# Two-layer decoder on eight cores: a unit of cross-attention in another order, its maxima as whole-array products

### What is the reference?

```python
q_hk = (hidden_q @ Wq.T).reshape(b, s, H, K)                    # H = 16 heads, s = 100 tokens
q_big = jnp.einsum('bshk,hkq->bshq', q_hk, w_kc_q)
kv_rope = kv_c * cos[None] + _rotate_half(kv_c) * sin[None]     # 1444 keys of 64
q_r = jnp.einsum('bshq,hqr->bhsr', q_big, W_qr)
k_r = jnp.einsum('bld,hdr->bhlr', kv_rope, W_kr)
attn = jax.nn.softmax(jnp.einsum('bhsr,bhlr->bhsl', q_r, k_r), axis=-1)
ctx_c = jnp.einsum('bhsl,bld->bhsd', attn, kv_rope)
ctx_lat = jnp.einsum('bhsd,hkd->bshk', ctx_c, w_kc_kv)
out = ctx_lat.reshape(b, s, H * K) @ Wo.T
```

### What does the change do?

A maximum's two products take all 128 rows of the array, the stacked halves `q_hl` against the doubled keys, instead of 64 rows each (`q_hl` and `q_odd`). So they wait for the low half of the query too. The queries have three buffers instead of two, and the query of unit U+2 is made in step 3 instead of 4. The maxima stand in pairs in steps 5 (of the unit two ahead), 0 and 2, behind the chunks, where there were one, two, one and two of them in steps 0 to 3. The row of maxima goes from step 5 to step 4, the sums from 3 to 4, the context copy from within step 5 to its end, and the keys of the next slot from a slot's third unit to its first. In the front part, the filler count of two stages grows (`quant_x` 3 to 5, `low1` 3 to 4), and VectorE's part of the head preparation comes one preparation point later. The renames of `i % 2` to `i % 3` in the query copies are left out below.

```diff
@@ -272,9 +272,9 @@
         keyrot = sb("keyrot", [KP, NCH, LAT])
         keyT_hi = [b.bitcast(F16)[:, 0:NKEY] for b in hid_room]
 
-        q_hl = [sb(f"q_hl{i}", [P, UQ], F16) for i in range(2)]
-        q_hm = [sb(f"q_hm{i}", [LAT + 1, UQ], F16) for i in range(2)]
-        q_odd = [sb(f"q_odd{i}", [P, HU], F16) for i in range(2)]
+        q_hl = [sb(f"q_hl{i}", [P, UQ], F16) for i in range(3)]
+        q_hm = [sb(f"q_hm{i}", [LAT + 1, UQ], F16) for i in range(3)]
+        q_odd = [sb(f"q_odd{i}", [P, HU], F16) for i in range(3)]
         pmax = sb("pmax", [T, UH, NPIECE])
         umax = sb("umax", [T, UH], F16)
...
@@ -402,7 +402,7 @@
 
 
 
-        FILL = {"x0_pause": 1, "oT1": 1, "ln3": 1, "normed": 2, "quant_x": 3, "quant_xT": 1, "qkv1": 1, "rope": 2, "low1": 3,
+        FILL = {"x0_pause": 1, "oT1": 1, "ln3": 1, "normed": 2, "quant_x": 5, "quant_xT": 1, "qkv1": 1, "rope": 2, "low1": 4,
                 "qT1": 1, "kT1": 1, "kT1_pause": 4, ("a1", 0, "scores"): 2, ("a1", 0, "turn"): 2, ("a1", 1, "scores"): 2,
                 "quant_o": 3, "out_a1": 2}
         FILL_NORM = 6
...
@@ -444,63 +444,59 @@
         EARLY_HEADS = HX // 2 // UNITS * (UNITS - 1)
 
 
-
         MAXIMA = UH // 2 * NPIECE
-        MAX_AT = (0, 1, 3, 4, MAXIMA, MAXIMA, MAXIMA)
-
         def maxima_of(U, lo, hi):
             return [("max", U, k) for k in range(lo, hi)]
 
-        KEYS_AT = (0, 2, 4)
+        KEYS_AT = (1, 3, 4)
         FFN = [("gate", 0), ("up", 0), ("gate", 1), ("up", 1)]
 
+        def two_maxima(U, n):
+            return maxima_of(U, 2 * n, 2 * n + 2) if U < NU else []
+
         def between(U, p):
-
 
             uses = []
             j, u = divmod(U, UNITS)
-            if U + 1 < NU:
-                uses += [maxima_of(U + 1, k, k + 1) for k in range(MAX_AT[p], MAX_AT[p + 1])]
+            if u == 0 and p in KEYS_AT and j < SLOTS - 1:
+                uses.append(("keys", j + 1, KEYS_AT.index(p)))
             if u == 1 and j > 0 and p == 1:
-                uses.append([("flip", j - 1, 0)])
+                uses.append(("flip", j - 1, 0))
             if u == 1 and 0 < j < SLOTS - 1 and 1 < p <= 1 + len(FFN):
-                uses.append([(FFN[p - 2][0], j - 1, FFN[p - 2][1])])
+                uses.append((FFN[p - 2][0], j - 1, FFN[p - 2][1]))
             if u == 2 and 0 < j < SLOTS - 1 and p == 1:
-                uses.append([("down", j - 1, 0)])
-            if u == UNITS - 2 and p in KEYS_AT and j < SLOTS - 1:
-                uses.append([("keys", j + 1, KEYS_AT.index(p))])
-            if p == 0 and u == UNITS - 2 and j + 1 < SLOTS:
-                uses.append([("turn", j + 1, 0)])
+                uses.append(("down", j - 1, 0))
+            if u == UNITS - 2 and p == 0 and j + 1 < SLOTS:
+                uses.append(("turn", j + 1, 0))
             return uses
 
         def unit_items(g):
+
 
 
             U, p = divmod(g, PAIRS)
             j, u = divmod(U, UNITS)
-            uses = between(U, p)
             chunks = [("chunk", n, 0) for n in (2 * g + 2, 2 * g + 3) if n < NU * NCH]
-            late = [("out_begin", j, 0)] if g == NPAIR - 1 else []
+            pairs = [("pair", g - 1, 0), ("pair", g, 0)]
+            if p == 0:
+                items = chunks + two_maxima(U + 1, 1)
+            elif p == 1:
+                items = chunks + pairs
+            elif p == 2:
+                items = chunks + two_maxima(U + 1, 2)
+            elif p == 3:
+                items = chunks + ([("query", U + 2, 0)] if U + 2 < NU else []) + pairs
+            elif p == 4:
+                items = chunks[:1] + ([("row", U + 1, 0)] if U + 1 < NU else []) + chunks[1:]
+                items += [("sums", U - 1, 0)] if U >= 1 else []
+            else:
+                items = chunks + two_maxima(U + 2, 0) + pairs
+                items += [("out", j - 1, 0)] if u == 0 and j > 0 else []
+                items += [("context", U, 0)]
+            items += between(U, p)
+            items += [("out_begin", j, 0)] if g == NPAIR - 1 else []
             if g in ROTATE_STEPS:
-                late.append(("rotate", 0, HALF * 4 + ROTATE_STEPS.index(g)))
-            everything = [use for group in uses for use in group]
-            pairs = [("pair", g - 1, 0), ("pair", g, 0)] if p % 2 else []
-            if p < PAIRS - 1:
-                maxima = [use for group in uses for use in group if use[0] == "max"]
-                first, second, rest = maxima[:1], maxima[1:], [use for group in uses for use in group if use[0] != "max"]
-                if p == 0:
-                    items = first + chunks + second
-                else:
-                    items = chunks[:1] + first + second + chunks[1:] + pairs
-                items += [("sums", U - 1, 0)] if p == 3 and U >= 1 else []
-                items += rest
-                items += [("query", U + 2, 0)] if p == PAIRS - 2 and U + 2 < NU else []
-                items += late
-            else:
-                items = [("row", U + 1, 0)] if U + 1 < NU else []
-                items += pairs
-                items += [("out", j - 1, 0)] if u == 0 and j > 0 else []
-                items += chunks[:1] + [("context", U, 0)] + chunks[1:] + everything + late
+                items.append(("rotate", 0, HALF * 4 + ROTATE_STEPS.index(g)))
             if j > 0 and (u, p) in NORM_AT and (j < SLOTS - 1 or NORM_AT[u, p].startswith("ln5")):
                 items.append((NORM_AT[u, p], j - 1, 0))
             return items
...
@@ -514,7 +510,7 @@
             ends = [("front_end", j, 0) for j in range(SLOTS)]
             return ends[:1] + [("turn", 0, 0)] + late + [("query", 0, 0)] + ends[1:] \
                 + maxima_of(0, 0, MAXIMA) + [("row", 0, 0), ("query", 1, 0)] \
-                + [("chunk", 0, 0), ("chunk", 1, 0)]
+                + [("chunk", 0, 0), ("chunk", 1, 0)] + two_maxima(1, 0)
 
         def tail():
...
@@ -895,8 +891,8 @@
                     pe.wait_ge(sem("chunk_exp"), n - len(SCORE) + 1)
                 K, at = chunk_keys(c), chunk_at(c)
                 out = psum[0:K, SCORE[n % len(SCORE)], 0:UQ]
-                mm(out, keyT_hi[j][:, at:at + K], q_hl[U % 2][:], True, False)
-                mm(out, keyT_lo[j][:, at:at + K], q_hm[U % 2][:], False, True).then_inc(sem("chunk_scores"), 1)
+                mm(out, keyT_hi[j][:, at:at + K], q_hl[U % 3][:], True, False)
+                mm(out, keyT_lo[j][:, at:at + K], q_hm[U % 3][:], False, True).then_inc(sem("chunk_scores"), 1)
 
             def value_pair(g):
...
@@ -965,14 +961,14 @@
 
                         j = i // UNITS
                         if k == 0:
-                            pe.wait_ge(sem("q_high"), i + 1)
+                            released(pe, ("query", i, 0))
                             if i % UNITS == 0 and j > 0:
                                 pe.wait_ge(sem("key_twice"), 16 * NPIECE * j)
                         heads, piece = k // NPIECE, k % NPIECE
                         lo, hi = chunk_at(piece * CPIECE), chunk_at((piece + 1) * CPIECE)
-                        for s, q in enumerate((q_hl, q_odd)):
-                            rows = slice(s * LAT, (s + 1) * LAT)
-                            last = mm(out[0:T, s, 0:hi - lo], q[i % 2][rows, heads * T:(heads + 1) * T], keyT_hi[j][rows, lo:hi])
+                        for s in range(2):
+                            at = (s * UH // 2 + heads) * T
+                            last = mm(out[0:T, s, 0:hi - lo], q_hl[i % 3][:, at:at + T], keyT_hi[j][:, lo:hi])
                         last.then_inc(sem("work_ready"), 1)
                         if i == 0:
                             fill(FILL_MAX)
...
@@ -1182,7 +1178,9 @@
                         exp_chunk(i)
                     elif what == "context":
                         act.wait_ge(sem("pairs_used"), (i + 1) * PAIRS)
-                        u = i % UNITS
+                        j, u = divmod(i, UNITS)
+                        if u == 0 and j > 0:
+                            act.wait_ge(sem("work_ready"), numbers[("out", j - 1, 0)] + 1)
                         run(ctxn[u // 2][:, u % 2 * HU:(u % 2 + 1) * HU], psum[:, ACC, 0:HU]).then_inc(sem("context_copied"), 1)
                     elif what in ("ln5_end", "final_end"):
...
@@ -1527,13 +1525,14 @@
                 front(j, stage)
                 if (stage, j) == (ROUND_AT, 0):
                     round_weights()
-                if (stage, j) in PREPARE:
-                    prepare_head(PREPARE[stage, j])
+                if PREPARE.get((stage, j), 0) > 0:
+                    prepare_head(PREPARE[stage, j] - 1)
                 if (stage, j) in EARLY_KEYS:
                     k = EARLY_KEYS[stage, j]
                     lower_keys(0, k, early_bank(k)).then_inc(sem("early_low"), 1)
                 if (stage, j) == ("hid_a", SLOTS - 1):
                     ones_row(0)
+            prepare_head(3 * HX - 1)
             walk(ITEMS)
 
         @block.gpsimd
```

(16 more changed lines are left out.)

### What does the profiler show before the change?

One profiled execution on the slowest core, in us unless ns is written; L12 is line 12 of the kernel. 1 busy time (PEld: TensorE's weight loads), 2 busy tenths in 40 slices (PEclk: granted clock), 3 DMA queues, 4 the chain that ended last, 5 costly groups with the idle time before them and its releaser, 6 DMA issues.

```text
span 515.8 us, 10819 instructions; the slowest of 8 cores (511.3 to 515.8 us)
## 1 busy us (share of the span) xinstructions
PE 480.1 (93%) x4180; PEld 334.6 (65%) x4180; DVE 343.5 (67%) x647; ACT 228.1 (44%) x630; POOL 286.8 (56%) x285
## 2 busy tenths in 40 slices
PE   8989899898899999888999999999999999999995
PEld 6866568876777777665556556765567655655574
DVE  1676767467437998788678877668856588676142
ACT  2623443124434566522555554536545355455411
POOL 9154511125157667320888997529866188687601
PEclk9999999999789999999999999999999999999999
DMA  7970000005412222300000000000000000000000
GB/s 205 287 181 1 1 1 1 1 2 159 148 37 72 72 74 72 119 1 1 2 1 11 6 1 1 1 11 15 0 1 3 5 20 1 0 2 1 2 1 17
DMA packets 13933, 19.88 MB, mean 39 GB/s; under 512 B 2571, under 2 KB 10024, under 8 KB 13882
## 3 DMA queue, kind: packets, MB, share of 16 engines
q1 hardware_dynamic: 13882, 19.18, 13.1%
HBM read 18.20 MB, written 0.41 MB: 36 GB/s over the span
## 4 chain that ended last, share of the span: by engine, by line
PE 69%; DVE 14%; ACT 7%; issue 4%; POOL 3%; DMA 2%; SPq 0%; ACTq 0%; POOLq 0%; DVEq 0%
PE psum L644 65%; DVE pmax L1501 4%; PE psum L748 2%; ACT prob_ring L1040 2%; POOL scores L1662 1%; DVE xf_tok L1268 1%; PE psum L690 1%; DMA prob_ring<-in_head_w 1%; DMA ident_sb<-in_ident 1%; ACT probsT L1040 1%; DVE stat L1260 1%; PE psum L841 1%; DVE kblock L1443 1%; ACT hid L1040 1%; ACT parts L1040 0%
## 5 line engine op out<-in xcount | busy, mean ns | idle before, releaser
L1040 ACT ACTIVATE prob_ring<-psum 120x400 f32<-120x400 f32 (+2 forms) x224 | 101.1, 466 | 137.0 <-PE psum L644 134.0
L1662 POOL TENSOR_TENSOR scores<-scores,prob_ring 120x800 f32<-120x800 f32 x63 | 119.3, 1893 | 19.3 <-ACT prob_ring L1040 13.5
L1501 DVE TENSOR_REDUCE pmax<-psum 100x2 f32<-100x960 f32 (+1 forms) x96 | 107.8, 1155 | 19.9 <-PE psum L644 19.7
L644 PE MATMUL psum<-prob_ring,ctx_tok 120*64 120x200 f32 (+1 forms) x768 | 75.6, 339 | 0.0
L644 PE MATMUL psum<-q_hl,hid 128*120 128x400 f16 (+1 forms) x192 | 69.7, 363 | 3.2 <-ACT q_hm L1040 1.1
L644 PEld LDWEIGHTS psum<-prob_ring,ctx_tok 120*64 120x64 f32 (+1 forms) x768 | 50.8, 136 | 18.6 <-issue 7.1
L644 PEld LDWEIGHTS psum<-q_hl,hid 128*120 128x120 f16 (+1 forms) x192 | 25.2, 131 | 42.9 <-issue 22.7
L644 PE MATMUL psum<-ones,ident_b 128*128 128x256 bf16 x360 | 52.9, 280 | 0.0
L644 PE MATMUL psum<-q_hm,kblock 65*121 65x400 f16 (+1 forms) x144 | 48.1, 334 | 0.0
L1662 POOL TENSOR_TENSOR scores<-prob_ring 121x800 f32<-121x800 f32 x16 | 30.1, 1882 | 24.6 <-ACT prob_ring L1040 24.2
L644 PE MATMUL psum<-hid,q_hl 64*100 64x480 f16 (+1 forms) x96 | 35.2, 392 | 5.9 <-DVE pmax L1501 2.6
(11 more groups left out here) (197 smaller groups left out, 915.5 us busy)
## 6 DMA issues: line engine op xcount, KB each, us to landing
prob_ring<-in_head_w SPq DMA_DIRECT2D x16, 288.0 KB, 2.8
f_W<-in_L_ffn_W SPq DMA_DIRECT2D x2, 1024.0 KB, 11.4
prob_ring<-in_head_w SPq DMA_DIRECT2D x16, 96.0 KB, 2.8
ctx_tok<-in_ctx SPq DMA_DIRECT2D x4, 360.0 KB
a_weights<-in_a_weights SPq DMA_DIRECT2D x2, 512.0 KB, 5.3
prob_ring<-in_head_w SPq DMA_DIRECT2D x16, 64.0 KB, 3.3
f_W<-in_L_ffn_w_gate SPq DMA_DIRECT2D x2, 512.0 KB, 4.5
a_weights<-in_L_ffn_w_up SPq DMA_DIRECT2D x2, 512.0 KB, 4.6
```

The source lines that it names most:

```text
L644: return nc.tensor.matmul(out, lhsT, rhs, start=start, stop=stop)
L1040: return nc.scalar.activation(out, in_, func, **kw)
L1501: V.tensor_reduce(pmax[:, heads:UH:UH // 2, piece:piece + 1], w[0:T, :, 0:chunk_at((piece + 1) * CPIECE) - chunk_at(piece * CPIECE)], AX.X ...
L1662: G.tensor_tensor(psums[0:K, :, :], old[0:K, :, :], prob[g % 4][0:K, :, :], ALU.add)\
```

### What were the times without the change?

| what | value |
|---|---|
| time, median of 3 runs | 518.47 us |
| the profiled execution's own time | 517.58 us |
| its span (slowest core, core 1) | 515.8 us |
| spans of the eight cores | 511.3 (core 7) to 515.8 us (core 1) |
| mean granted TensorE clock | 0.988 (core 1) to 0.999 (core 7) |
| busy: PE, DVE, ACT, POOL | 480.1, 343.5, 228.1, 286.8 us |
| chain that ended last | PE 69%, DVE 14%, ACT 7%, issue 4% |

### What was expected?

TensorE was taken to set the pace in the long cross-attention part, at 15.45 us a unit. 518.5 less 7 us of waiting and 2 us in the front part gave 509.5 us, between 501 and 518.

### Faster or slower?

The kernel now needs 2.6% more time.

The changed kernel takes 534.91 us (median of 4 runs, 531.34 to 536.41) against 517.99 us before (median of 4 runs). The ratio on record, over runs in the fast state alone, is 1.0256, with a 95% interval of 1.0191 to 1.0322; the quotient of the two medians would be 1.033. The changed kernel is slower clear of the noise, though the interval does not settle whether by more than 2%. The prediction was 509.5 us with a range to 518.

The account below looks back on a forecast made before the run.

Parts of the forecast that it names:

- The new product form costs TensorE nothing: Cross-attention maxima: whole-array products give and cost nothing, about 2.4 us of TensorE a unit in either form.
- The banks are free when they are wanted: Cross-attention units: maxima two at a time in three steps, another step's work between, find their PSUM banks free.
- The strongest way to the other side: Maxima pair holding four of five banks waits for the sums' reciprocal, 0.8 us in each of 16 units: 524 us.
- Half of the 14 us of waiting comes back, 7 us: Cross-attention units: TensorE waits about 0.9 us a unit, 14 us in all; the new order saves about 7 us.
- The front part gives 2 us: Ahead of the units: fillers may spare some cores the clock dip, VectorE stops waiting for head weights; together about 2 us.

Follow-up runs that it names:

- the last two experiments: Changed kernel with split rows and sums in step 3: 521.95 us, 1.0038 times before; kernel before with whole-array maxima alone: 524.65 us, 1.0057 times before.

### Why was the prediction wrong?

In the fourteen units from GpSimd's first total of the probabilities to its fifteenth (a unit is four heads of one slot) the loss has two causes: the whole-array form of the maxima, and the place of the sums. With the maxima's products put back to split rows and the sums put back to step 3, all else kept, these units fall from a median of 229.0 us to 217.8 us, below the 220.9 us of before, and the kernel from 1.0256 times the time of before to 1.0038 times (1.0001 to 1.0074). That is not the whole loss: on the slowest cores 10.5 of 18.7 us lay ahead of the units, and with both causes undone the first total still comes at up to 263.5 us, after 255.9 before. The units, now shorter than before, make up for that.

Core 1 in these units (a fall is 3 to 4 us at the lower clock level; a longer stretch counts as two):

| kernel | fourteen units | TensorE busy | TensorE idle | falls of the clock |
|---|---|---|---|---|
| before | 220.9 us | 213.9 us | 7.0 us | 0 |
| before, with whole-array maxima | 223.8 us | 215.9 us | 7.9 us | 0 |
| changed | 229.0 us | 217.5 us | 11.5 us | 2 |
| changed, with split rows | 221.5 us | 208.0 us | 13.5 us | 0 |
| changed, with the sums in step 3 | 222.1 us | 211.9 us | 10.2 us | 0 |
| changed, with both | 217.6 us | 206.7 us | 10.9 us | 2 |

- **"The new product form costs TensorE nothing": wrong, the first of three steps that failed.** The prediction averaged lone maxima (0.45 us split, 0.40 whole) and adjacent ones to 2.4 us a unit for either form. The new order has adjacent ones alone, and it is there that split rows are best: two products on 64 rows each run side by side, so that a pair of maxima holds the engine for 0.54 us, against 0.81 us in the whole-array form. With what entering and leaving the split form costs, 0.14 us remain for each pair, three pairs in a unit, 42 in fourteen units: an estimated 5.9 us. With only this undone the units took 221.6 us (median) instead of 229.0. On cores with equally many falls of the clock it is 224.7 instead of 229.0 us (two) and 226.3 instead of 230.7 (three): 4.3 or 4.4 us, and the rest is falls that most cores then did not have. In the old order, where half of the groups are lone, the same form added 2.9 us to the units and made the kernel 1.0057 times as long.
- The Trainium skill, TensorEngine Tiling (Array Packing), section Key Properties, says both things: tiles run independently and in parallel, and a change of the tiling mode drains TensorE. The trace agrees: the halves start at the same 294.20 us, and the step from a score product to a split maximum is 0.27 us, to a whole-array one 0.18 us.
- **"The banks are free when they are wanted": wrong, the second.** The sums moved to step 4, next to the pair of maxima of step 5, which needs four of the five banks. The second maximum waited for VectorE's reciprocal (5.0 us in 7 places) and, in the first unit of a slot, whose keys now stand there too, for reciprocal, multiplication and keys in a row (3.7 us in 2 places, the longest 2.0 us). Behind a wait of 1.95 us the granted clock fell to its lower level: the same values of two chunk pairs took 2.88 us on one core and 1.57 us on another that had not fallen. With the sums alone put back to step 3 the units took 222.0 us, at a clock of 1.00 on all cores. TensorE still waited some 10 us there, but for at most 1.2 us at a time: the long waits and all falls had gone. The falls are an estimated 3.2 of these 7 us (two a core, 1.6 us each); TensorE's idle time fell by 1.3 us, and what made up the rest was not traced.
- The strongest way to the other side had named this wait: 0.8 us in each of 16 units, 524 us. The mechanism was right; it stood in 9 places, not 16, and its price was as much the clock behind it as the wait. What was missing on top was the price of the form.
- VectorE's multiplication of the context by the reciprocal took 0.37 to 1.76 us; in the longest wait on the slowest core it took 1.40 us (322.13 to 323.53), and ended some 0.2 us after the additions that GpSimd made from 319.36 to 323.30. The Trainium skill, SBUF — State Buffer, section Who interferes with whom, says that an operation of VectorE with two inputs in SBUF and one of GpSimd that reads it keep each other out for a whole instruction. The durations fit this; that it is the cause is not shown, since no run here took GpSimd's addition away.
- **"Half of the 14 us of waiting comes back, 7 us": the third, wrong in its size and in its mechanism.** The 14 us were what remained of a unit behind estimated work. In the fourteen units of the kernel before TensorE was idle for 7.0 us, so there was half as much to win, and in every form of the new order it was idle for longer, 10.2 to 13.5 us. With the two costs out, the new order does have 3.1 us less in the units than before (217.8 against 220.9), but from less busy time (206.7 against 213.9 us on core 1), not from less waiting. Which of the other moves saved the busy time was not shown.
- **"The front part gives 2 us": not seen.** The added fillers did keep six of eight cores at the upper level from 110 to 150 us, where seven of eight had fallen before, but with VectorE's preparation of the last head behind all its other front work TensorE waited 2.0 us for it ahead of the units on most cores. On the cores whose clock did not stay down, the first total came at 255.3 to 256.7 us, after 251.4 to 255.9 before: a wait of 1.1 us for the low half of the first query and the next slot's keys, now in the first unit, stand ahead of it too. With the front part's changes undone the kernel took 1.0233 times the time of before (1.0166 to 1.0301), the same within the intervals.
- **What stays open: the lower clock from about 207 to 227 us on some cores**, which makes the slowest core of the changed kernel some 9 us longer than its undisturbed ones (534.5 against 524.0 to 525.3). On every core that fell it follows a wait of 1.2 to 3.4 us for the last head's weights, the last of whose loads landed up to 7.0 us after its issue, where the kernel before had at most 5.2. With a 1 MB load moved out from behind these loads the waits fell from up to 3.4 us to 1.2 us and one core instead of four fell. In the profiles with the new front part and this load in its place 16 of 32 cores fell there, in those with the old front part 2 of 24; with both causes in the units undone 5 of 8 cores fell and the kernel was still within 0.4% of before. That is one profiled execution of each kernel. The one of the kernel before shows no fall there, but in 14 of the 19 executions of it beside the last two experiments at least one core has a mean clock of 0.982 or less, against 0.988 or more in the profiled one; such a mean does not say where the clock was low. Why the new front part falls there more often was not shown.

### What carries over to other kernels?

Price a change of form in the order in which the new kernel will use it: a form that is even on average lost here because the same change put all its uses side by side, where the old form was at its best. When an item is moved next to one that needs most of a shared pool of banks, follow the bank to the instruction that frees it and add up what stands ahead of that on its engine. Waiting that is worked out as the remainder of estimated work should be checked against the engine's idle time in the profile. A total of waits is not their price: here each fall of the clock behind one cost about 1.6 us more.

### What did the runs show of the hardware?

A wait did not decide alone whether the clock fell: behind 1.95 to 1.97 us in the same place of the same execution core 3 fell to the lower level and core 0 did not, and for the last head's weights core 6 fell behind 1.2 us in one kernel and stayed at the upper level behind 1.7 us in the kernel before. Shorter waits were followed by a fall too: 1.09 us for the reciprocal on core 0 of the changed kernel (448.42 us), while behind 1.11 us for it core 1 stayed up with the sums in step 3 (362.76 us). Two split products of 480 columns on different rows cost little more than one: from one maximum to the next it was 0.24 us (294.20 to 294.44) where two whole-array products took 0.40.
